# Decoder layer on one core: the Query/key products of seven head pairs as seven half-size products in place of eight, their weights combined by GpSimd

## The chip, the cores and the metric

The kernel runs on one core of one Trainium2 chip. A core has TensorE (PE: matrix products from SBUF into eight PSUM banks; PEld is its loading of the stationary operand), VectorE (DVE), ScalarE (ACT), GpSimd (POOL), and SyncE (SP), which here issues nearly all DMAs. Each engine runs its own list of instructions in order; semaphores order them against each other. The metric is the device time of one execution in microseconds (us), lower is better.

## The reference: what is computed

One decoder layer on x of shape (8, 112, 512), so 896 tokens of width 512, in float32. The change concerns the first block, causal self-attention with 16 heads of width 128:

```python
q = jnp.einsum('bsd,hed->bhse', x, W_Q)
k = jnp.einsum('bsd,hed->bhse', x, W_K)
v = jnp.einsum('bsd,hed->bhse', x, W_V)
scores = jnp.einsum('bhse,bhme->bhsm', q, k) * scale
scores = jnp.where(causal, -1e9, scores)
z = jnp.einsum('bhsm,bhme->bhse', softmax(scores), v)
out = jnp.einsum('bhse,hde->bsd', z, W_O)      # x = layernorm(x + out)
```

After it come a gated linear cross-attention over a context of (8, 375, 512), with weights Wkv, Wq, Wg and Wo, and a mixture of eight experts (two per token), each with a layer norm behind it.

## The kernel before

**Arithmetic.** Each large float32 product is made of three passes in the type fp32r (`PASSES`): an operand is split into a high half, which ScalarE rounds (`split_hi`, L1169), and a low half, which VectorE subtracts (`split_lo`, L1510), and high x high, high x low and low x high are added in a PSUM bank. `products` (L323) issues 3 matmuls per block of 128 of the inner dimension, so 12 for the width of 512.

**Attention.** The 16 heads are worked off as 8 pairs p = 0 to 7. The first pair's Q and K are made by `proj_first` (L664) while x and the weights arrive. The later seven are made by `proj(p)`: for Q and K, each of two heads and two halves of the tokens (512 and 384 columns), 12 matmuls, alternating between banks 1 and 0; ScalarE copies each result out (`qk_evac`) to qT or kT. qT is ordered by batch (7 x 112 tokens, then the eighth batch's tokens in pieces of 16), and xT and kT by tiles of 128 columns, 112 of one batch and 16 of the eighth. The order on TensorE in a round p of the loop is written out by hand:

```python
for p in range(NP_ - 1):
    scores(p)                  # L641: 32 small matmuls into banks 2 to 5
    if p >= 1:
        out_proj(p - 1)        # L323, w_o: 7 tiles of 6 matmuls
    proj(p + 1)                # L323, w_qkv
    ...                        # transposes (L723), V products, values (L737)
```

The last round, p = 7, has the same scores and output projection, and behind them the first context products `ctx_k(0)`, `ctx_v(0)` (L323, w_kv,cT). On VectorE a round is: `mask(p)` (L1557 and L1561, on the scores of four groups), `add_out(p - 1)` (L1544, seven adds of a bank into acc; TensorE's tile n >= 4 waits for add n - 4 of the same call), `wo_low(p)`, `divide(p)`, the low halves of a pair two ahead (`w_low`), copies of transposes, V and z, and z's low halves. On ScalarE: `exps(p)` (L1211, sixteen of 112 x 112), `wo_high(p)` (waits for the last output tile, since w_o has one buffer), `qk_evac`, `w_high`, and `z_high` (L1221). w_qkv has two buffers. Pairs 5 and 6 also round the first two batches of the context (`c_high`, `c_low`; `ctx_k(0)` waits for the first `c_low`), and w_kv (`kv_high`, `kv_low`); its load waits for the V products of pair 6 (`v_mm`). SyncE issues the loads in a written-out order too, each behind a wait until its buffer is free.

GpSimd has no work in the attention stage; later it makes reciprocal roots, the product pr = gl x sg of the experts (L557) and indirect DMAs.

## Time and profile before

| | us |
|---|---|
| median of 3 runs | 837.08 (836.7 to 837.89) |
| profiled execution, first to last instruction | 835.1 |
| PE busy | 820.7 (98%) |
| DVE busy | 483.5 (58%) |
| ACT busy | 316.9 (38%) |
| POOL busy | 110.4 (13%) |
| mean granted TensorE clock | 0.991 of full |

The profiled execution's own time is its span of 835.1; between it and the median lie 2.0 us. Matmuls are pipelined, so the duration printed for a group of them runs a little past the start of the next group; from one start to the next is what a group takes. Rows of a timeline merge like instructions that follow each other (x96), and a bracket at the end tells how long the engine had been idle and what released it; a row without a bracket had no idle time ahead of it. Consecutive instructions of VectorE and ScalarE overlap by about 0.1 us.

### The profile page before, as it was taken

To read this page: it belongs to the slowest core of one execution; us is meant where nothing else is said; L and a number is where in the kernel's file an instruction comes from. 1 tells how busy PE (TensorE), PEld (TensorE's weight loads), DVE (VectorE), ACT (ScalarE), POOL (GpSimd) and SP (SyncE) were. 2 spreads that over 40 slices of the span, in tenths; PEclk is the share of its full clock that TensorE was granted. 3 is DMA by queue.
4 is the path that set the end of the run, shared out by engine and by line. 5 is a ranking of instruction groups with operands and counts; after the bars stand their busy time and mean duration, and the time that the engine had idled before them with its cause. 6 is when DMAs were issued, how large, how long until landed. Compare 5 with 4: busy or idle time off the path is not lost.

```text
span 835.1 us, 12689 instructions
## 1 busy us (share of the span) xinstructions
PE 820.7 (98%) x4909; PEld 727.6 (87%) x4909; DVE 483.5 (58%) x935; ACT 316.9 (38%) x713; POOL 110.4 (13%) x98
## 2 busy tenths in 40 slices
PE   9999999999999999999999999999998999999996
PEld 7999898989999898988889888888876988888884
DVE  4536445363636455384962234545578788777775
ACT  4543324242433324352344212122134365555534
POOL 0000000000000000000100000101123245555542
PEclk9999999999999999999999999999997999999998
DMA  9990734615030003003110011110056856666346
GB/s 315 336 342 13 221 127 145 199 54 156 7 101 7 26 4 129 2 6 138 54 38 0 1 38 38 63 38 27 26 227 236 260 187 202 207 200 173 66 85 191
DMA packets 36414, 97.83 MB, mean 117 GB/s; under 512 B 7112, under 2 KB 9672, under 8 KB 33664
## 3 DMA queue, kind: packets, MB, share of 16 engines
q1 hardware_dynamic: 32592, 88.73, 31.9%
q0 software_dynamic: 3760, 8.26, 4.6%
q8 instruction: 40, 0.66, 0.3%
q14 instruction: 22, 0.18, 0.1%
HBM read 64.14 MB, written 31.92 MB: 115 GB/s over the span
## 4 chain that ended last, share of the span: by engine, by line
PE 94%; DVE 3%; issue 1%; ACT 1%; DMA 0%; POOL 0%; POOLq 0%; DVEq 0%
PE bank L323 72%; PE bank L737 3%; PE bank L641 3%; PE bank L771 3%; PE bank L664 2%; PE bank L832 2%; PE bank L1083 2%; PE bank L723 1%; PE bank L1041 1%; PE bank L809 1%; PE bank L1030 1%; PE bank L858 1%; DVE w_gu L1510 0%; DMA raw_x<-in_x_t_dram 0%; PE bank L818 0%
## 5 line engine op out<-in xcount | busy, mean ns | idle before, releaser
L323 PE MATMUL bank<-w_kv,cT 128*125 128x512 f32 x576 | 143.5, 400 | 0.0
L323 PE MATMUL bank<-xT,w_qkv 128*128 128x512 f32 (+1 forms) x672 | 137.5, 365 | 0.0
L323 PEld LDWEIGHTS bank<-xT,w_qkv 128*128 128x128 f32 x672 | 122.1, 188 | 14.7
L323 PEld LDWEIGHTS bank<-w_kv,cT 128*125 128x125 f32 x576 | 104.1, 186 | 23.7
L323 PE MATMUL bank<-x_g,w_gu 128*128 128x288 f32 x768 | 107.5, 297 | 0.6 <-DVE x_g L1510 0.5
L323 PEld LDWEIGHTS bank<-x_g,w_gu 128*128 128x128 f32 x768 | 103.4, 188 | 2.3 <-issue 1.6
L527 POOL TENSOR_TENSOR ln_rs<-ln_ve,half 128x1 f32<-128x1 f32 (+2 forms) x16 | 11.5, 723 | 615.6 <-DVE ln_ve L1639 603.5
L323 PE MATMUL bank<-w_o,zT 128*128 128x512 f32 x336 | 78.7, 392 | 0.0
L323 PE MATMUL bank<-w_qkv,xT 128*128 128x256 f32 x588 | 77.3, 287 | 0.0
L323 PEld LDWEIGHTS bank<-w_o,zT 128*128 128x128 f32 x336 | 62.4, 188 | 12.7
L323 PEld LDWEIGHTS bank<-w_qkv,xT 128*128 128x128 f32 x588 | 72.2, 191 | 0.0
L1510 DVE TENSOR_TENSOR w_qkv<-raw_w,w_qkv 128x1024 fp32r<-128x1024 f32 x21 | 25.7, 1224 | 56.6 <-ACT w_qkv L1169 56.6
L1211 ACT ACTIVATE prob<-prob,neg_max 112x112 f32<-112x112 f32 x128 | 47.8, 375 | 21.6 <-DVE neg_max L1561 21.6
L1238 ACT ACTIVATE relu_c<-bank 125x512 f32<-125x512 f32 x24 | 14.3, 597 | 108.6 <-PE bank L323 108.6
L1221 ACT CAST zT<-bank 128x448 fp32r<-128x448 f32 x32 | 17.0, 533 | 92.6 <-PE bank L737 92.6
L323 PE MATMUL bank<-w_dn,hT 128*128 128x512 f32 (+1 forms) x204 | 49.6, 395 | 0.0
L1510 DVE TENSOR_TENSOR w_gu<-raw_gu,w_gu 128x1024 fp32r<-128x1024 f32 x32 | 49.1, 1542 | 0.0
L574 POOL DMA_INDIRECT y_acc<-y,meta x21 | 39.2, 1867 | 38.5 <-DMA y_acc<-y,meta 24.9
L1605 DVE SCALAR_TENSOR_TENSOR phi_k<-exp_c,relu_c 125x512 f32<-125x512 f32 x24 | 16.6, 690 | 47.9 <-ACT exp_c L1239 47.9
L323 PEld LDWEIGHTS bank<-w_dn,hT 128*128 128x128 f32 (+1 forms) x204 | 36.5, 183 | 8.7
L1544 DVE TENSOR_TENSOR acc<-acc,bank 128x512 f32<-128x512 f32 x49 | 32.8, 683 | 18.0 <-PE bank L323 18.0
L1533 DVE COPY V<-bank 128x512 f32<-128x512 f32 (+1 forms) x32 | 20.0, 624 | 39.7 <-PE bank L323 39.7
(183 smaller groups left out, 1233.9 us busy)
## 6 DMA issues: line engine op xcount, KB each, us to landing
x_rows<-blank SPq DMA_DIRECT2D x9, 2084.0 KB, 16.6
raw_gu<-in_w_gu_dram SPq DMA_DIRECT2D x8, 2048.0 KB, 8.0
raw_w<-in_w_qkv_dram SPq DMA_DIRECT2D x22, 512.0 KB, 9.3
raw_dn<-in_w_down_dram SPq DMA_DIRECT2D x8, 1024.0 KB, 5.8
raw_c<-in_ctx_t_dram SPq DMA_DIRECT2D x8, 750.0 KB, 4.4
raw_o<-in_w_o_dram SPq DMA_DIRECT2D x8, 512.0 KB, 4.4
xg<-x_rows SPq DMA_DIRECT2D x7, 512.0 KB, 6.6
raw_kv<-in_w_kv_dram SPq DMA_DIRECT2D x2, 1024.0 KB, 6.7
```

What stands on the lines that cost most here:

```text
L323: last = nc.tensor.matmul(mm_out, lhs(a, k), rhs(b, k), start=(k == 0 and i == 0), stop=(k == n - 1 and i == 2))
L574: nc.gpsimd.indirect_dma_start(y_acc, bass.IndirectOffsetOnAxis(ap=number(k, rows).bitcast(U32), axis=0), y[0:rows, slot(k), :], None, bou ...
L641: mm = nc.tensor.matmul(banks[2 + g][0:S, j * S:(j + 1) * S], qT[:, h, (hf * BH + j) * S:(hf * BH + j + 1) * S], batch_of(kT[:, h], hf * B ...
L664: mm = nc.tensor.matmul(banks[j][:, half_in(hf)], w_first[:, part, a, k, h * E:(h + 1) * E], xT[:, b, k, half_of(hf)], start=(k == 0 and i ...
L737: mm = nc.tensor.matmul(banks[6 + g % 2][:, j * S:(j + 1) * S], V[0:S, p % 2, hf * BH + j, h * E:(h + 1) * E], probT[0:S, g % 2, j, :], st ...
L771: mm = nc.tensor.matmul(banks[4 + g // 2][:, (g % 2) * G1:(g % 2 + 1) * G1], phi_k[0:CM, n % 3, g * P:(g + 1) * P], v_c[0:CM, n % 3, g, :] ...
L832: mm = nc.tensor.matmul(bank("wo", n)[:, :], xT[:, a, k, n * P:(n + 1) * P], w_xo[:, b, k, :], start=((a, b, k) == (0, 0, 0)), stop=((a, b ...
L1211: e = nc.scalar.activation(prob[0:S, g, j, :], prob[0:S, g, j, :], ACT.Exp, bias=neg_max[0:S, i:i + 1], scale=-1.0, accum_out=exp_sum[0:S, ...
L1221: nc.scalar.copy(zT[:, 0, h, hf * HALF:(hf + 1) * HALF], banks[6 + g % 2][:, 0:HALF])\
L1510: return nc.vector.tensor_tensor(dst, src, bits(hi), ALU.subtract)
L1533: nc.vector.tensor_copy(V[:, p % 2, 2 * j:2 * j + n, :], banks[(1 + j) % 2][:, 0:n * 2 * E].rearrange("p (a c) -> p a c", a=n))\
L1544: nc.vector.tensor_tensor(acc[:, n, :], acc[:, n, :], banks[OUT_BANK[n]][:, :], ALU.add)\
```

## The change

Strassen's identity is used for the product of the stacked weights [Q; K] of one head with x. The inner dimension is cut in two (rows `top`, `low`: 256 each), and the columns in two (`near`, `far`: 64 of each tile of 128). The four quarter results are then sums of seven products of half size in place of eight. A product (`part`) is 2 blocks x 3 passes = 6 matmuls of 448 columns into one bank. Its left operand is a quarter of the weights or a combination of quarters, its right operand a quarter of x (`near(xT)`, `far(xT)`) or a combination (x_c, four of them).

- VectorE makes x's four combinations once, at the start (`x_combine`, seven subtractions, 3584 elements in each partition), and x_c is split like other operands (`xc_high`, `xc_low`: 1792 elements, twice each).
- GpSimd makes the weights' four combinations for each pair (`qk_combine`, each of 512 elements in a partition), in one buffer, behind the last product of the pair before.
- The weights are now one buffer w_qk of seven left operands; the high and low halves of a pair come in four pieces of 1024, 512, 1024 and 1024 elements, and w_v apart, in one buffer too.
- `proj_head` replaces `proj`. A head uses four banks; three are re-used within it: ScalarE copies a partial sum out (`part_copy`), TensorE adds more products in the same bank, and VectorE adds the bank to what was copied (`head_add`, three a head).
- The loads of w_kv and of context batch 0 wait for the last `part` of pair 7 (`part_mm`), since they share the memory of x_c and w_qk. The context's high and low halves move to the last round.
- acc is loaded on the constants' semaphore; w_g's load also waits for w_q's high half.

The diff, cut to its core:

```diff
-            def weights_in(p):
-                for j in range(3):
-                    if p == 1:
-                        sp.wait_ge(m["w0_lo"], len(FIRST))
-                    else:
-                        sp.wait_ge(m["w_lo"], 3 * (p - 2) + j + 1)
-                    sp.dma_start(raw_w[:, j], t["w_qkv"][p, :, j]).then_inc(in_w[j], 16)
-
-            weights_in(1)
+            def qk_weights_in(p):
+                if p == 1:
+                    sp.wait_ge(m["w_lo"], len(FIRST) - 1)
+                else:
+                    sp.wait_ge(m["w_lo"], len(FIRST) + 4 * (p - 1))
+                for j in range(2):
+                    sp.dma_start(raw_w[:, j], t["w_qkv"][p, :, j]).then_inc(in_qk, 16)
+
...
+            sp.wait_ge(m["w_lo"], len(FIRST) + 4 * (NP_ - 1))
+            sp.wait_ge(m["wv_lo"], NP_ - 1)
+            sp.dma_start(raw_c[1], t["ctx_t"][1]).then_inc(in_c[1], 16)
+            sp.wait_ge(m["part_mm"], 14 * (NP_ - 1))
             sp.dma_start(raw_kv[:, 0:2], t["w_kv"][:, 0:2]).then_inc(in_kv[0], 16)
             sp.dma_start(raw_kv[:, 2:4], t["w_kv"][:, 2:4]).then_inc(in_kv[1], 16)
+            sp.dma_start(raw_c[0], t["ctx_t"][0]).then_inc(in_c[0], 16)
...
+            def qk_combine(p, i):
+                dst, a, b, op = ((raw_qk[:, 6:8], raw_w[:, 1, 0:2], raw_w[:, 1, 2:4], ALU.add),
+                                 (raw_qk[:, 10:12], raw_w[:, 0, 0:2], raw_w[:, 1, 0:2], ALU.subtract),
+                                 (raw_qk[:, 8:10], raw_qk[:, 6:8], raw_w[:, 0, 0:2], ALU.subtract),
+                                 (raw_qk[:, 12:14], raw_w[:, 0, 2:4], raw_qk[:, 8:10], ALU.subtract))[i]
+                if i == 0:
+                    pool.wait_ge(in_qk, 32 * p)
+                    pool.wait_ge(m["combined"], 4 * p)
+                    if p >= 2:
+                        pool.wait_ge(m["part_mm"], 14 * (p - 1))
+                if i >= 2:
+                    pool.wait_ge(m["combined"], 4 * p + (1, 3)[i - 2])
+                nc.gpsimd.tensor_tensor(dst, a, b, op).then_inc(m["combined"], 1)
+
...
-            def proj(p):
-                w = w_qkv[p % 2]
-                for j in range(8):
-                    part, h, hf = j // 4, (j // 2) % 2, j % 2
-                    if j % 4 == 0:
-                        pe.wait_ge(m["w_lo"], 3 * (p - 1) + part + 1)
-                    if j < 2 and p >= 2:
-                        pe.wait_ge(m["o_add"], NT * (p - 2) + NT - 1)
-                    if j < 2 and p == 1:
+            def part(mm_out, block, rhs, first):
+                for kk in range(2):
+                    for i, (a, b) in enumerate(PASSES):
+                        mm = nc.tensor.matmul(mm_out[:, 0:HALF], block(a, kk), rhs(b, kk), start=(first and kk + i == 0),
+                                              stop=(kk == 1 and i == 2), skip_group_check=True)
+                mm.then_inc(m["part_mm"], 1)
+
+            def proj_head(p, h):
+                u, v, w, z = ((7, 0, 1, 6), (3, 5, 4, 2))[h]
+                parts, lows = 4 * (2 * (p - 1) + h), len(FIRST) + 4 * (p - 1)
+
+                def of(i):
+                    return lambda a, kk: w_qk[:, a, 2 * i + kk, h * E:(h + 1) * E]
+
+                def made(i):
+                    return lambda b, kk: x_c[:, b, 2 * i + kk, :]
+
+                def free_of(k):
+                    if h:
+                        pe.wait_ge(m["masked"], 4 * p)
+                    elif p >= 2:
+                        pe.wait_ge(m["o_add"], NT * (p - 2) + k)
+                    else:
                         pe.wait_ge(m["v_out"], 4)
-                    if j >= 2:
-                        pe.wait_ge(m["qk_out"], 8 * p + j - 1)
-                    products(banks[(1 + j) % 2][:, half_in(hf)], lambda a, k: w[part][:, a, k, h * E:(h + 1) * E],
-                             lambda b, k: xT[:, b, k, half_of(hf)], KC).then_inc(m["q_mm"], 1)
+
+                if h == 0:
+                    pe.wait_ge(m["w_lo"], lows + 1)
+                free_of(4)
+                part(banks[u], of(0), lambda b, kk: near(xT[:, b, kk, :]), True)
+                if h == 0:
+                    pe.wait_ge(m["w_lo"], lows + 3)
+                    if p == 1:
+                        pe.wait_ge(m["x_lo"], KC + 1)
+                free_of(5)
+                part(banks[v], of(3), made(0), True)
+                free_of(6)
+                part(banks[w], of(1), lambda b, kk: near(xT[:, b, 2 + kk, :]), True)
+                if h == 0 and p == 1:
+                    pe.wait_ge(m["x_lo"], KC + 2)
+                pe.wait_ge(m["part_out"], parts + 1)
+                part(banks[u], of(4), made(2), False)
+                if h == 0:
+                    pe.wait_ge(m["w_lo"], lows + 4)
+                pe.wait_ge(m["part_out"], parts + 2)
+                part(banks[v], of(6), lambda b, kk: far(xT[:, b, 2 + kk, :]), False)
+                free_of(7)
+                part(banks[z], of(2), made(3), True)
+                pe.wait_ge(m["part_out"], parts + 3)
+                part(banks[u], of(5), made(1), False)
 
...
+            def part_copy(p, h, i):
+                n = 14 * (p - 1) + 7 * h
+                act.wait_ge(m["part_mm"], n + (1, 2, 4, 6)[i])
+                if h == 0 and i == 0:
+                    act.wait_ge(m["s_mm"], 4 * p)
+                src = banks[((7, 0, 7, 6), (3, 5, 3, 2))[h][i]][:, 0:HALF].rearrange("p (n c) -> p n c", n=NT)
+                own_q, last_q = batches_of(qT[:, h])
+                if i == 0:
+                    c = nc.scalar.copy(own_q[:, :, 0:P // 2], src)
+                elif i == 1:
+                    c = nc.scalar.copy(far(kT[:, h]), src)
+                elif i == 2:
+                    nc.scalar.copy(own_q[:, :, P // 2:S], src[:, :, 0:S - P // 2])
+                    c = nc.scalar.copy(last_q, src[:, :, S - P // 2:P // 2])
+                else:
+                    c = nc.scalar.copy(near(kT[:, h]), src)
+                c.then_inc(m["part_out"], 1)
 
...
+            def x_combine():
+                gap = S - P // 2
+                own = raw_x[:, :, 0:NT * S].rearrange("p k (n c) -> p k n c", c=S)
+                last = raw_x[:, :, NT * S:T].rearrange("p k (n c) -> p k n c", c=PART)
+                made = raw_xc.rearrange("p (i k) (n c) -> p i k n c", i=4, n=NT)
+                t1, t3, t2, t4 = (made[:, i] for i in range(4))
+                top, low = slice(0, 2), slice(2, 4)
+
+                def less(dst, a, b):
+                    return nc.vector.tensor_tensor(dst, a, b, ALU.subtract)
+
+                less(t1[:, :, :, 0:gap], own[:, top, :, P // 2:S], own[:, top, :, 0:gap])
+                less(t1[:, :, :, gap:P // 2], last[:, top], own[:, top, :, gap:P // 2]).then_inc(m["combined"], 1)
+                less(t3[:, :, :, 0:gap], own[:, low, :, P // 2:S], own[:, top, :, P // 2:S])
+                less(t3[:, :, :, gap:P // 2], last[:, low], last[:, top]).then_inc(m["combined"], 1)
+                dve.wait_ge(m["combined"], 1)
+                less(t2[:, :, :, 0:gap], own[:, low, :, P // 2:S], t1[:, :, :, 0:gap])
+                less(t2[:, :, :, gap:P // 2], last[:, low], t1[:, :, :, gap:P // 2]).then_inc(m["combined"], 1)
+                dve.wait_ge(m["combined"], 3)
+                less(t4, own[:, low, :, 0:P // 2], t2).then_inc(m["combined"], 1)
+
...
+            def head_add(p, h, i):
+                u, v, w = ((7, 0, 1), (3, 5, 4))[h]
+                n, c = 14 * (p - 1) + 7 * h, 4 * (2 * (p - 1) + h)
+                own_q, last_q = batches_of(qT[:, h])
+
+                def tiled(k):
+                    return banks[k][:, 0:HALF].rearrange("p (n c) -> p n c", n=NT)
+
+                dve.wait_ge(m["part_mm"], n + (3, 5, 7)[i])
+                dve.wait_ge(m["part_out"], c + (1, 3, 4)[i])
+                if i == 0:
+                    last = nc.vector.tensor_tensor(own_q[:, :, 0:P // 2], own_q[:, :, 0:P // 2], tiled(w), ALU.add)
+                elif i == 1:
+                    far_q = own_q[:, :, P // 2:S]
+                    nc.vector.tensor_tensor(far_q, far_q, tiled(v)[:, :, 0:S - P // 2], ALU.add)
+                    last = nc.vector.tensor_tensor(last_q, last_q, tiled(v)[:, :, S - P // 2:P // 2], ALU.add)
+                else:
+                    k = kT[:, h].rearrange("p (n s c) -> p s n c", s=2, c=P // 2)
+                    last = nc.vector.tensor_tensor(k, k, tiled(u).unsqueeze(1).to_broadcast([P, 2, NT, P // 2]),
+                                                   ALU.add)
+                last.then_inc(m["qk_out"], 1)
 
...
                     add_out(p - 1)
                     wo_low(p)
-                divide(p)
-                if p + 2 < NP_:
-                    for j in range(3):
-                        w_low(p + 2, j)
-                if p + 3 >= NP_:
-                    c_low(p + 3 - NP_)
+                if p:
+                    divide(p)
+                for i in range(3):
+                    head_add(p + 1, 0, i)
+                if p == 0:
+                    divide(p)
+                v_weights_low(p + 1)
+                for i in range(3):
+                    head_add(p + 1, 1, i)
                 prob_turned(p, 0)
                 prob_turned(p, 1)
                 for g in range(4):
                     v_evac(p + 1, g)
                     z_low(p, g)
-                    if p + 2 == NP_ and g in (1, 2):
-                        kv_low(g - 1)
+                    if p + 2 < NP_ and g == 1:
+                        qk_weights_low(p + 2, 0)
+                    if p + 2 < NP_ and g == 2:
+                        qk_weights_low(p + 2, 1)
+                    if p + 2 == NP_ and g >= 2:
+                        kv_low(g - 2)
                     if g < 2:
                         prob_turned(p, g + 2)
+                if p + 2 < NP_:
+                    qk_weights_low(p + 2, 2)
+                    qk_weights_low(p + 2, 3)
             p = NP_ - 1
             mask(p)
             nc.vector.memset(v_c[:, :, :, P:G1], 1.0).then_inc(m["ones_col"], 1)
             add_out(p - 1)
             wo_low(p)
+            c_low(0)
+            c_low(1)
```

**VectorE, from the last values of a round to the output projection's adds.** The names: zT is the output of `values`, w_qk the new weights' buffer, raw_qk GpSimd's combinations. In the changed kernel:

```order
L1638 TENSOR_TENSOR w_qk<-raw_w,w_qk 128x512
L1720 COPY V<-bank 128x256
L1638 TENSOR_TENSOR zT<-bank,zT 128x448
L1638 TENSOR_TENSOR w_qk<-raw_qk,w_qk 128x1024 x2
L1742 SCALAR_TENSOR_TENSOR prob<-bank,causal 112x448
L1746 TENSOR_REDUCE neg_max<-prob 112x4
```

and in the kernel before:

```order
L1533 COPY V<-bank 128x256
L1510 TENSOR_TENSOR zT<-bank,zT 128x448
L1557 SCALAR_TENSOR_TENSOR prob<-bank,causal 112x448
L1561 TENSOR_REDUCE neg_max<-prob 112x4
```

Two low halves of 1024 elements have come between z's last low half and the mask, and with it the adds behind the mask.

**VectorE, the last round, behind the mask.** In the changed kernel:

```order
L1729 TENSOR_TENSOR acc<-acc,bank 128x512 x3
L1638 TENSOR_TENSOR w_o<-raw_o,w_o 128x1024
L1638 TENSOR_TENSOR cT_58<-raw_c_60,cT_58 128x1500
L1638 TENSOR_TENSOR cT_59<-raw_c_61,cT_59 128x1500
L2061 MEMSET raw_dnb 128x512
```

and before:

```order
L1544 TENSOR_TENSOR acc<-acc,bank 128x512 x3
L1510 TENSOR_TENSOR w_o<-raw_o,w_o 128x1024
L1862 MEMSET raw_dnb 128x512
L1568 RECIPROCAL exp_inv<-exp_sum 112x16
```

The two low halves of the context, cT, stood in earlier rounds and now stand behind w_o's.

**TensorE, behind the output projection of a round.** In the changed kernel, for one head:

```order
L329 MATMUL bank<-w_o,zT 128x512 x42
L728 MATMUL bank<-xT,w_qk 128x448 x6
L728 MATMUL bank<-x_c,w_qk 128x448 x6
L728 MATMUL bank<-xT,w_qk 128x448 x6
L728 MATMUL bank<-x_c,w_qk 128x448 x6
L728 MATMUL bank<-xT,w_qk 128x448 x6
L728 MATMUL bank<-x_c,w_qk 128x448 x12
```

and before, for both heads' Q:

```order
L323 MATMUL bank<-w_o,zT 128x512 x42
L323 MATMUL bank<-xT,w_qkv_52 128x512 x12
L323 MATMUL bank<-xT,w_qkv_52 128x384 x12
L323 MATMUL bank<-xT,w_qkv_52 128x512 x12
L323 MATMUL bank<-xT,w_qkv_52 128x384 x12
```

Blocks of 12 matmuls of two widths have become parts of 6 of one width, 42 a head for Q and K together.

## Rows read from the trace of the kernel before

**Rows 1.** The page: span, the chain that ended last, a DMA issue
```profile
span 835.1 us, 12689 instructions
...
PE 94%; DVE 3%; issue 1%; ACT 1%; DMA 0%; POOL 0%; POOLq 0%; DVEq 0%
...
raw_kv<-in_w_kv_dram SPq DMA_DIRECT2D x2, 1024.0 KB, 6.7
```

**Rows 2.** Timeline, third round: start us, us, engine line operation [idle before <-releaser]
```profile
120.70 3.31 PE L641 MATMUL bank<-kT,qT 128*112 128x112 f32 x32
...
122.01 0.61 DVE L1557 SCALAR_TENSOR_TENSOR prob<-bank,causal 112x448 f32<-112x448 f32 x1
...
123.78 9.81 PE L323 MATMUL bank<-w_o,zT 128*128 128x512 f32 x42
...
126.75 1.28 DVE L1544 TENSOR_TENSOR acc<-acc,bank 128x512 f32<-128x512 f32 x2
...
133.43 19.63 PE L323 MATMUL bank<-xT,w_qkv 128*128 128x512 f32 x96
...
152.90 0.93 PE L723 MATMUL bank<-ident,prob 112*112 112x112 f32 x8
...
161.79 0.53 ACT L1221 CAST zT<-bank 128x448 fp32r<-128x448 f32 x1 [3.62 <-PE bank L737]
...
168.07 3.31 PE L641 MATMUL bank<-kT,qT 128*112 128x112 f32 x32
```

**Rows 3.** Timeline of TensorE, the later products with w_q and w_g
```profile
429.57 17.06 PE L323 MATMUL bank<-xT,w_q 128*128 128x448 f32 x84
446.46 19.36 PE L323 MATMUL bank<-xT,w_g 128*128 128x448 f32 x96
```

**Rows 4.** Timeline, the first pair's end and the first round
```profile
17.00 1.23 DVE L1510 TENSOR_TENSOR w_o<-raw_o,w_o 128x1024 fp32r<-128x1024 f32 x1 [1.21 <-ACT w_o L1169]
...
21.47 0.53 ACT L1200 COPY qT<-bank 128x448 f32<-128x448 f32 x1 [4.51 <-PE bank L664]
...
25.47 10.23 PE L323 MATMUL bank<-w_first,xT 128*128 128x256 f32 x84
...
36.60 0.61 DVE L1557 SCALAR_TENSOR_TENSOR prob<-bank,causal 112x448 f32<-112x448 f32 x1
...
37.90 0.39 ACT L1211 ACTIVATE prob<-prob,neg_max 112x112 f32<-112x112 f32 x1 [9.46 <-DVE neg_max L1561]
...
38.61 19.71 PE L323 MATMUL bank<-xT,w_qkv 128*128 128x512 f32 x96
```

**Rows 5.** Timeline, the last round
```profile
358.84 0.61 DVE L1557 SCALAR_TENSOR_TENSOR prob<-bank,causal 112x448 f32<-112x448 f32 x1
...
360.62 9.81 PE L323 MATMUL bank<-w_o,zT 128*128 128x512 f32 x42
...
363.63 1.23 DVE L1544 TENSOR_TENSOR acc<-acc,bank 128x512 f32<-128x512 f32 x2
...
370.26 3.42 PE L323 MATMUL bank<-w_kv,cT 128*125 128x512 f32 x14
...
370.52 1.05 ACT L1169 CAST w_o<-raw_o 128x1024 fp32r<-128x1024 f32 x1 [4.30 <-PE bank L323]
371.60 1.23 DVE L1510 TENSOR_TENSOR w_o<-raw_o,w_o 128x1024 fp32r<-128x1024 f32 x1 [0.45 <-ACT w_o L1169]
```

**Rows 6.** Groups by line and shape: count | busy us, mean ns | idle before us
```profile
L1510 DVE TENSOR_TENSOR w_gu<-raw_gu,w_gu 128x1024 fp32r<-128x1024 f32 x32 | 49.1, 1542 | 0.0
...
L1510 DVE TENSOR_TENSOR cT<-raw_c,cT 128x1500 fp32r<-128x1500 f32 x8 | 13.7, 1717 | 19.8 <-ACT cT L1169 19.8
...
L1169 ACT CAST cT<-raw_c 128x1500 fp32r<-128x1500 f32 x8 | 11.6, 1446 | 0.0
```

**Rows 7.** The tile pr on GpSimd: duration ns least/median/most, starts
```profile
L557 POOL TENSOR_TENSOR pr<-gl,sg x32: 817/902/1667, 651.6 to 806.6; 128x288 f32<-128x288 f32 x32
```

**Rows 8.** Stretch: us, busy PE PEld DVE ACT POOL, granted clock, DMA, GB/s
```profile
629.20:639.40 10.20, 7.80 (x24) 5.87 (x24) 9.14 (x38) 3.61 (x6) 5.02 (x4) 0.50 0.72 287
```

201 lines of the change are left out of this document (133 added, 68 removed).

## The prediction

> **What bounds the kernel now.** I read the page first: its chain of work that ended last is 94% TensorE, in a span of 835.1 us [rows 1]. The median of the runs is 837.08 us, 2.0 above that span; I make the sum against the span and carry the difference to the median. Then I read the timeline of one round of the attention stage, which says what the changed stage is limited by. In the third round TensorE starts the scores at 120.70, the output projection at 123.78, the Q/K products at 133.43 and the transposes at 152.90, with no idle time printed in any of these rows [rows 2]. The 96 Q/K products take 152.90 - 133.43 = 19.47 us. A round is 168.07 - 120.70 = 47.37 us. The rounds are alike: the row of 96 products stands seven times, 19.6 to 19.7, once per later pair. VectorE and ScalarE have idle time in brackets in most of their rows. So time taken from TensorE is time of the kernel, as long as no other engine's work becomes the last to arrive.
>
> **TensorE's gain.** For a later pair the change issues 2 heads x 7 parts x 6 = 84 matmuls of 448 columns, where 48 of 512 and 48 of 384 stood. The trace has 84 matmuls of exactly 448 columns in one block, those of w_q, from 429.57 to 446.46: 16.89 us [rows 3]. The weight loads alternate with them as they would here. The gain is 19.47 - 16.89 = 2.58 us a pair, 7 x 2.58 = **18.1 us**. Bounds: the columns alone fell by 12.5%, which on 19.47 would be 2.43 (17.0 in all), and w_g's 96, the row behind, take 19.36 with their tail, 0.2 each, which makes 2.67 a pair or 18.7. Three of the seven parts read xT in pieces of 64 columns, and no row prices such reads for this type; the scores read kT in pieces of 16 for one batch in eight and show no gap, so I take nothing.
>
> **The start: +0.1.** Before, ScalarE began to copy the first Q blocks at 21.47 and TensorE went on to the V products at 25.47, straight from its own work [rows 4]. V needs the first two Q blocks copied. Now ScalarE must first round x_c. VectorE can begin the seven subtractions (3584 elements a partition) when w_o's low half ends at 17.00 + 1.23 = 18.2; at 1717 ns for 1500 elements [rows 6] they take 4.1, with two waits for itself 4.4, to 22.6. The second rounding of 1792 elements takes 1446 x 1792 / 1500 = 1.7, to 24.35, and four copies of Q 1.1 (two of about 0.44 and two of 0.11 to 0.2), to 25.5. V starts about 0.1 later. If the subtractions were 1 us slower, 1.1 later.
> Also at the start, the low halves of w_qk stand between the V copies and the first mask. The third fits before the last V copy, the fourth and the wait behind the third do not: the mask starts at about 38.1 instead of 36.60 [rows 4]. Part 4 of the first head needs a copy that ScalarE makes behind the first four exps: 38.1 + 1.3 (mask and maximum, as 36.60 to 37.90) + 1.5 + 0.6 = 41.5 (0.39 for each of four exps as at 37.90, overlapping a little). TensorE reaches part 4 at 38.61 + 0.1 + 18 x 0.201 = 42.3. This costs nothing, with 0.8 to spare.
>
> **Every round from the second: +0.5 each.** Here a stall arises that the idle VectorE does not cover. In each of rounds 2 to 7 the two low halves of the combined weights (1024 elements each, 1.23 as w_o's [rows 5], 1.14 from start to start since neighbours overlap by 0.09) now stand directly ahead of the mask. The mask moves from 122.01 to 124.29, and the first add of the output projection, which began at 126.75, to 129.03, and it ends 0.69 later (two take 1.28 with the overlap), at 129.72 [rows 2]. Queued behind it is what TensorE waits for: the fifth tile of the output projection takes a bank that this add frees. A tile takes (133.43 - 123.78) / 7 = 1.38, so the fifth is due at 123.78 + 4 x 1.38 = 129.29. It waits 0.43, and with the passing of the semaphore 0.5. The next adds follow every 0.6, faster than tiles, so nothing more is lost. Six rounds give **+3.0**. Ends: 0 if VectorE overlaps a little more, 6 x 1 = 6 if either low half itself is late. The rest of what VectorE gets (six adds a pair, v_w's low half) falls beside 17 us of products, where before it idled.
>
> **The last round: +4.3.** Before, the context's low halves were made in pairs 5 and 6, and the first product with w_kv followed the output projection at once, at 370.26 [rows 5]. Now both stand behind w_o's low half, and that can't move: it waits for w_o's high half, which waits for the last output product (370.52 on ScalarE, 371.60 on VectorE). So c_low(0) starts at 371.60 + 1.14 = 372.74, takes 1.72 [rows 6] and ends at 374.46; TensorE starts at about 374.55, **4.3** later. ScalarE's part, c_high(0), is ahead of the exps and done long before. In this round a w_kv low half moves behind the last z, so the mask starts some 1.5 later than at 358.84; the first add then ends at 363.63 + 1.5 + 0.69 = 365.8, the fifth tile is due at 360.62 + 5.5 = 366.1, and nothing is lost. Behind it VectorE's division for the last pair moves with TensorE, which has 24 products of 512 columns (5.5 us at 1.38 for six) ahead of needing it.
> The loads of w_kv are now issued at the end of the last Q/K products, 15.2 us before the last round (152.90 to 168.07 is the same stretch). They land 6.7 after issue [rows 1], the context behind them perhaps 4 later; ScalarE wants the first behind the third z, about 13 after the issue (one V block behind the second z's 9.4), and the last after 19. Hidden, with 5 to spare; without this cover each late us would be one of TensorE's.
>
> **GpSimd: nothing.** Its four combinations of 512 elements follow the last product of a pair. Its only like rows are 288 elements in 0.817 to 1.667 us, median 0.902 [rows 7], so a combination takes 1.5 to 3.0, I take 1.6 (the median, scaled), four 6.4. ScalarE wants the third when it has copied the second z, at 161.79 + 0.53 - 152.90 = 9.4 after the products [rows 2], and the fourth one z later. The Trainium skill (GPSIMD Engine Reference, "Performance versus the Vector engine") speaks against this placing: plain elementwise arithmetic belongs on VectorE, which does it twice as fast. From its 4497 ns for 2048 elements I estimate 1.1 us each; on VectorE the four would be about 0.6 each by that, but they would then stand in the queue that the six stalls come from. The rows' price hides either way.
>
> **Sum.** -18.1 + 0.1 + 3.0 + 4.3 = -10.7: span 824.4, median **826.4 us**, 1.3% faster.
>
> **The rivals.**
> *The clock falls in the new wait.* The last round gets 4.3 us in which TensorE has nothing. The only low stretch after the start, 629.2 to 639.4, has a granted clock of 0.50, that is 1.2 GHz, and TensorE busy for only 7.80 of its 10.20 us [rows 8]. If the clock falls, products of w_kv run at half speed until it is granted again. Were that stretch repeated with dense work it would cost at most 5.1; less, if dense work brings the clock back sooner, and I take 2.5. Time: 829, up to 831.5. Against it: the wait is short and stands between dense work. The Trainium skill (TensorE: Matmul & The Clock Gate, "Why this matters for your kernels") warns that an idle gap between bursts of matmuls sends the engine back to its lower level; by that rule this rival is the case. The trace shows a fall only after several short gaps, not after one of 4 us.
> *The waits are not there.* If the output projection's stall vanishes (0.43 is close to what I can read from overlaps) the time is 826.4 - 3.0 = 823.4.
> *GpSimd is late, and the kernel slower.* If a combination takes d, the fourth ends 0.25 + 4d after the products. From there to the first add are 1.05 + 0.5 + 0.6 (high half, z and its low half) + 2.3 + 4.7 + 0.7 = 9.9, and the fifth tile is due 15.2 + 8.6 = 23.8 after the products: each round loses more once 4d passes 14, at d = 3.5 us, and the kernel is slower than before from d = 4.0 (1.8 more in each of six rounds against 10.7). At d = 5 it loses 6 x 6 = 36: 862. The slowest row scaled, 3.0, does not reach it. Weak, unless VectorE's two-input work holds GpSimd up: w_gu's low halves took 1542 ns beside a working GpSimd for the same 1024 elements that take 1.23 us elsewhere [rows 5, 6], so they do disturb each other.
> *The pieces of 64 columns are slow.* 36 of 84 matmuls a pair, 252 in all. At 20 ns each it is +5: 831.5; it would need 42 ns each to eat the gain.
>
> **How the numbers follow.** As forecast (824.5 to 828): 0.51. Clock falls (828 to 831.5): 0.24. Waits smaller (822 to 824.5): 0.11. Slow pieces, or late parts of a us or so a round (829 to 835): 0.06. GpSimd or another engine late enough to eat the gain or more: 0.08, of which 0.03 ends within 0.2% and 0.05 slower. A range of 822.8 to 831.5 leaves out about 0.16. Faster by more than 0.2%, which is about what can be told from no change: 0.92; within it 0.03; slower 0.05.
>
> **What would show it.** Right: a round's products take 16.9 us; an idle of about 0.5 before TensorE's output tiles, released by VectorE's acc adds, in six rounds; one wait of about 4.3 before the first w_kv product, released by cT's low half; rounds of 45.3 instead of 47.4; granted clock still 1.0 after that wait. Wrong: GpSimd's combinations over 3.5 us, ScalarE's w_qk rows with idle time put down to GpSimd; waits inside the seven parts for ScalarE's copies; low clock near 365.

## The result, and the profile after

The changed kernel takes 830.47 us in the median of 4 runs (828.57 to 832.38), the kernel before 837.06 beside it; the ratio is 0.9921, 95% interval 0.9904 to 0.9937. It is 0.8% faster, 6.6 us, where 10.7 were forecast. The profiled execution is the one of 830.49, with a span of 828.5 us.

The waits of TensorE come first, since the forecast says where new ones should be. Columns: engine and line, released by what, us in total, times, longest.

```profile
PE bank L329 <- DVE cT L1638: 4.1, 1, 4.1
PE bank L974 <- DVE idle L1998: 1.6, 1, 1.6
PE bank L945 <- DVE chosen L1934: 1.5, 1, 1.5
PE bank L329 <- DVE acc L1729: 1.5, 6, 0.2
```

The first and the fourth row are new: one wait of 4.1 for cT's low half, and six for the adds. The other two were there before.

The third round on TensorE and VectorE, with the answers to [rows 2]:

```profile
116.96 3.31 PE L680 MATMUL bank<-kT,qT 128*112 128x112 f32 x32
118.26 2.35 DVE L1638 TENSOR_TENSOR w_qk<-raw_qk,w_qk 128x1024 fp32r<-128x1024 f32 x2
120.03 5.73 PE L329 MATMUL bank<-w_o,zT 128*128 128x512 f32 x24
120.53 0.62 DVE L1742 SCALAR_TENSOR_TENSOR prob<-bank,causal 112x448 f32<-112x448 f32 x1
125.27 3.11 DVE L1729 TENSOR_TENSOR acc<-acc,bank 128x512 f32<-128x512 f32 x5
126.00 4.37 PE L329 MATMUL bank<-w_o,zT 128*128 128x512 f32 x18 [0.24 <-DVE acc L1729]
130.21 1.37 PE L728 MATMUL bank<-xT,w_qk 128*128 128x448 f32 x6
...
147.23 0.93 PE L798 MATMUL bank<-ident,prob 112*112 112x112 f32 x8
...
162.40 3.31 PE L680 MATMUL bank<-kT,qT 128*112 128x112 f32 x32
```

The fourteen parts take 147.23 - 130.21 = 17.02 us where 96 products took 19.47. The two low halves stand ahead of the mask (118.26), the first add starts at 125.27, and the last 18 output products (tiles five to seven) wait. The printed idle, 0.24, is only a part of it: the seven tiles take 130.21 - 120.03 = 10.18 from start to end, before 133.43 - 123.78 = 9.65, so 0.53. A round is 162.40 - 116.96 = 45.44, before 47.37.

The last round, which answers to [rows 5]:

```profile
347.31 9.81 PE L329 MATMUL bank<-w_o,zT 128*128 128x512 f32 x42
...
358.29 1.22 DVE L1638 TENSOR_TENSOR w_o<-raw_o,w_o 128x1024 fp32r<-128x1024 f32 x1
359.43 3.35 DVE L1638 TENSOR_TENSOR cT<-raw_c,cT 128x1500 fp32r<-128x1500 f32 x2
361.20 7.42 PE L329 MATMUL bank<-w_kv,cT 128*125 128x512 f32 x24 [4.08 <-DVE cT L1638]
368.45 0.93 PE L798 MATMUL bank<-ident,prob 112*112 112x112 f32 x8
```

And the same two rows of the kernel before, which its own section does not show as far as this:

```profile
370.26 5.76 PE L323 MATMUL bank<-w_kv,cT 128*125 128x512 f32 x24
375.86 0.93 PE L723 MATMUL bank<-ident,prob 112*112 112x112 f32 x8
```

The context's first product starts 361.20 - 347.31 = 13.89 behind the first output product, before 370.26 - 360.62 = 9.64: the wait is worth 4.25. And the 24 products that follow take 7.25 in place of 5.60. The granted clock of such stretches says why (columns: stretch, us, busy PE, PEld, DVE, ACT, POOL with counts, granted clock, DMA share, GB/s):

```profile
357.10:361.20 4.10, 0.02 (x2) 0.01 (x1) 4.10 (x6) 2.39 (x2) 0.00 (x0) 1.00 0.00 0
361.20:366.00 4.80, 4.80 (x14) 3.76 (x15) 4.40 (x7) 0.15 (x1) 0.00 (x0) 0.64 0.00 0
366.00:370.00 4.00, 4.00 (x24) 3.29 (x23) 2.04 (x4) 0.93 (x2) 0.00 (x0) 1.00 0.00 0
```

TensorE has nothing for 4.1 us at full clock; then, with work again, the mean granted clock of 4.8 us is 0.64, a fall to the lower level (1.2 GHz) for most of it, and it is back by 366. That is the first rival of the prediction, and the median of 830.47 lies in the range that it gave for it, 828 to 831.5, not in the 824.5 to 828 of the forecast itself.

The account, from starts of TensorE's groups in the two profiled executions:

| piece | forecast | measured |
|---|---|---|
| start, to the first head product (38.61, now 39.23) | +0.1 | +0.6 |
| seven pairs, 7 x (19.47 - 17.02) | -18.1 | -17.15 |
| waits for the adds, six rounds | +3.0 | +3.2 |
| wait before w_kv's product | +4.3 | +4.25 |
| the 24 products behind it at low clock | 0 | +1.65 |
| everything behind 368.45 (before 375.86) | 0 | +0.8 |
| span | -10.7 | -6.6 |

The 3.2 is what is left of the stretch from the first head product to the last scores: 357.54 - 38.61 = 318.93 before, 344.23 - 39.23 = 305.00 now, 13.93 less, where the products alone give 17.15.

### The profile page after: what moved, and what is told of

It is laid out like the page before. It is cut to its first block, busy times and chain, and to the rows that moved or that the text cites. A ratio compares the mean times of both kernels' runs of the same rounds, so it can differ in the third digit from the quotient of the medians.

```text
span 828.5 us, 12661 instructions
## 1 busy us (share of the span) xinstructions
PE 808.2 (98%) x4825; PEld 717.4 (87%) x4825; DVE 533.6 (64%) x1014; ACT 330.1 (40%) x715; POOL 149.5 (18%) x126
## 4 chain that ended last, share of the span: by engine, by line
PE 84%; DVE 8%; issue 3%; DMA 2%; ACT 1%; POOL 0%; SPq 0%; POOLq 0%; DVEq 0%; ACTq 0%
PE bank L329 51%; PE bank L728 14%; PE bank L814 3%; PE bank L848 3%; PE bank L703 2%; PE bank L909 2%; DVE prob L1742 2%; DVE w_qk L1638 2%; PE bank L798 1%; PE bank L1161 1%; PE bank L1119 1%; DVE acc L1729 1%; PE bank L886 1%; DMA acc<-y_acc 1%; PE bank L935 1%
## 5 line engine op out<-in xcount | busy, mean ns | idle before, releaser
L329 PE MATMUL bank<-w_v,xT 128*128 128x256 f32 x672 | 87.5, 286 | 0.0
L329 PEld LDWEIGHTS bank<-w_v,xT 128*128 128x128 f32 x672 | 82.4, 191 | 0.0
L329 PE MATMUL bank<-w_o,zT 128*128 128x512 f32 x336 | 80.5, 395 | 1.5 <-DVE acc L1729 1.5
L329 PEld LDWEIGHTS bank<-w_o,zT 128*128 128x128 f32 x336 | 62.0, 188 | 16.4 <-DVE acc L1729 4.0
L728 PE MATMUL bank<-x_c,w_qk 128*128 128x448 f32 x336 | 75.0, 365 | 0.0
L728 PEld LDWEIGHTS bank<-x_c,w_qk 128*128 128x128 f32 x336 | 63.1, 188 | 5.0
L570 POOL TENSOR_TENSOR raw_qk<-raw_w 128x512 f32<-128x512 f32 x14 | 20.2, 1463 | 248.2 <-PE bank L728 227.1
L728 PE MATMUL bank<-xT,w_qk 128*128 128x448 f32 x252 | 57.9, 365 | 0.0
L728 PEld LDWEIGHTS bank<-xT,w_qk 128*128 128x128 f32 x252 | 47.3, 188 | 3.9
L1790 DVE SCALAR_TENSOR_TENSOR phi_k<-exp_c,relu_c 125x512 f32<-125x512 f32 x24 | 16.6, 691 | 49.5 <-ACT exp_c L1348 49.5
L1638 DVE TENSOR_TENSOR w_gu<-raw_gu,w_gu 128x1024 fp32r<-128x1024 f32 x32 | 47.0, 1477 | 0.0
L593 POOL TENSOR_TENSOR pr<-gl,sg 128x288 f32<-128x288 f32 x32 | 34.1, 1098 | 55.1 <-ACT sg L1535 54.7
```

The lines of the kernel that those rows point to most:

```text
L329: last = nc.tensor.matmul(mm_out, lhs(a, k), rhs(b, k), start=(k == 0 and i == 0), stop=(k == n - 1 and i == 2))
L570: nc.gpsimd.tensor_tensor(dst, a, b, op).then_inc(m["combined"], 1)
L593: nc.gpsimd.tensor_tensor(pr[:, q % 2], gl[:, q % 2], sg[:, q % 2], ALU.mult)\
L728: mm = nc.tensor.matmul(mm_out[:, 0:HALF], block(a, kk), rhs(b, kk), start=(first and kk + i == 0), stop=(kk == 1 and i == 2), skip_group_ ...
L1638: return nc.vector.tensor_tensor(dst, src, bits(hi), ALU.subtract)
L1790: nc.vector.scalar_tensor_tensor(phi_k[0:CM, n % 3, :], exp_c[0:CM, n % 2, :], 1.0, relu_c[0:CM, n % 2, :], ALU.min, ALU.add).then_inc(m[" ...
```

## The experiments

Three theories stood behind these runs: both waits come from where an instruction stands in VectorE's queue; the fall of the clock comes from TensorE's idling; and the rest of the miss is the pace of the products. All kernels change the changed kernel unless it is said otherwise, and an interval belongs to the ratio to the kernel before, run beside them. The executions of the changed kernel spread from 828.57 to 832.38, so a stretch of the traces tells small differences better than the medians do.

**The mask first.** The last two low halves of the combined weights go behind the fourth add.

```diff
                     if p + 2 == NP_ and n in (1, 3):
                         kv_low(2 + n // 2)
+                    if p + 2 < NP_ and n == 3:
+                        qk_weights_low(p + 2, 2)
+                        qk_weights_low(p + 2, 3)
...
-                if p + 2 < NP_:
-                    qk_weights_low(p + 2, 2)
-                    qk_weights_low(p + 2, 3)
             p = NP_ - 1
```

> The changed kernel with one thing moved: VectorE makes the low halves of the last two sets of combined weights behind the fourth add of the output projection, not ahead of the mask. Theory (the mask and with it the first add is late because of them): the wait of TensorE before the fifth output tile (0.53 us a round) goes, 6 x 0.53 = 3.2 us, time 827.3. The wait before the context's first product and the low clock behind it stay. Rival 1 (the wait had another cause, a bank or ScalarE): 830.5. Rival 2 (the products now wait for these low halves, which end about 3 us before the output tiles do, or for the later adds): slower than 830.5.

Measured: 827.65 (827.26 to 828.23), 0.9888 of the kernel before, interval 0.9873 to 0.9903. The list of waits has no row for acc's adds any more, and the wait for cT is still 4.1. The median is 2.8 lower; in the trace the stretch from the first head product to the last scores takes 341.29 - 39.57 = 301.72 in place of 305.00, so all of the 3.2 is back, and the cause is the place ahead of the mask.

**The context early.** The two buffers change places, so that batch 0 has the one that is free before the last Q/K products. Its load, its high half and its low half move with it; the diff is cut.

```diff
-        cT = [r(f"cT{s}", 26112 + 3000 * s, (KC, SC)) for s in range(2)]
+        cT = [r(f"cT{s}", 29112 - 3000 * s, (KC, SC)) for s in range(2)]
...
+                    elif g == 0:
+                        c_high(0)
                     z_high(p, g)
...
-            c_high(0)
             exps(p)
...
+                    if p + 2 == NP_ and g == 1:
+                        c_low(0)
...
             wo_low(p)
-            c_low(0)
             c_low(1)
```

> The changed kernel with the two buffers of the context exchanged, so that batch 0 lies in the one that is free early; its high half stands ahead of the last pair's first z on ScalarE and its low half behind the second z on VectorE, in place of behind w_o's low half. Theory (4.1 us of waiting and 1.65 us of products at half clock, both from that place in the queue): the wait shrinks to what VectorE's adds still ask for, about 0.7, the clock stays at 1.0 near 365, and the time falls by 3.4 + 1.65 = 5.0 to 825.4. Rival 1 (the fall of the clock is chance, or comes from elsewhere, such as the stalls of 0.5): the wait goes but the low stretch stays, 827.1. Rival 2 (the load or the high half is late where it now stands and holds up the z of the last pair): above 827.

Measured: 825.33 (824.55 to 826.95), ratio 0.9855, interval 0.9840 to 0.9870. TensorE in its last round:

```profile
347.42 9.81 PE L329 MATMUL bank<-w_o,zT 128*128 128x512 f32 x42
358.04 5.85 PE L329 MATMUL bank<-w_kv,cT 128*125 128x512 f32 x24 [0.81 <-DVE acc L1730]
363.72 0.93 PE L798 MATMUL bank<-ident,prob 112*112 112x112 f32 x8
```

The wait is 0.81 and has another releaser: the sixth add, which had been hidden behind the longer wait. The 24 products are back to 363.72 - 358.04 = 5.68, so the clock did not fall.

**Both.** The two edits above in one kernel.

> The two moves before this one together. Theory (they are independent): 830.5 - 3.2 - 5.0 = 822.3. Rival (VectorE is full in the last round, so one move gives back what the other gains): 824 to 825.

Measured: 821.44 (820.88 to 821.89), ratio 0.9809, interval 0.9795 to 0.9822. Alone the moves gave 2.8 and 5.1, which is 7.9, and together they give 9.0. The 1.1 more is within the spread of the executions: by the stretches of its trace the kernel gains 3.3 before the last scores (301.71), 3.27 in the wait (354.68 - 344.06 = 10.62 in place of 13.89) and 1.61 in the 24 products (360.32 - 354.68 = 5.64), 8.2 in all. The moves don't disturb each other.

**Work in the wait.** TensorE gets 14 products that nobody reads, in the bank that the context's first product overwrites.

```diff
-                if c == 0:
-                    pe.wait_ge(m["c_lo"], b + 1)
...
                 o = take(late, "ck", n)
+                if n == 0:
+                    for _ in range(14):
+                        nc.tensor.matmul(o[:, :], w_kv[:, 0, 0, 0:P], w_kv[:, 0, 0, 0:D], start=True, stop=True)
+                if c == 0:
+                    pe.wait_ge(m["c_lo"], b + 1)
```

> The changed kernel with 14 extra products of 512 columns that TensorE does in the last round's wait (their result is overwritten), about 3.2 us of the 4.1. The wait for the low half of cT stays as long, TensorE only isn't idle in it. Theory (the clock falls because TensorE idles there): granted clock 1.0 throughout, w_kv's first 24 products in 5.6 in place of 7.25 us, time 830.5 - 1.65 = 828.8. Rival (the clock falls for another reason, or by chance): 830.5, with the low stretch as before.

Measured: 828.97 (828.80 to 830.31), ratio 0.9901, interval 0.9886 to 0.9916. Timeline and stretches of this kernel:

```profile
357.82 3.44 PE L827 MATMUL bank<-w_kv 128*128 128x512 f32 x14 [0.80 <-DVE acc L1732]
361.10 5.84 PE L329 MATMUL bank<-w_kv,cT 128*125 128x512 f32 x24
366.77 0.93 PE L798 MATMUL bank<-ident,prob 112*112 112x112 f32 x8
```

```profile
357.10:361.10 4.00, 3.28 (x15) 2.55 (x15) 4.00 (x5) 2.40 (x2) 0.00 (x0) 1.00 0.00 0
361.10:366.00 4.90, 4.90 (x22) 3.97 (x22) 4.81 (x8) 1.09 (x2) 0.00 (x0) 1.00 0.00 0
```

The product with w_kv starts as late as before, 13.89 behind the output projection (361.10 - 347.21), but the clock is 1.00 and the 24 products take 5.67. Nothing but TensorE's own activity in the wait differs. This separates the price of the wait (4.25) from that of the clock (7.25 - 5.67 = 1.58 in the traces, 1.5 in the medians), and shows that the idling brings the clock down.

**The wait in the kernel before.** Here the kernel before is changed, by the place of two instructions alone.

```diff
-                if p + 3 >= NP_:
-                    c_low(p + 3 - NP_)
                 prob_turned(p, 0)
...
             wo_low(p)
+            c_low(0)
+            c_low(1)
             dve.wait_ge(m["wo_lo"], NP_)
```

> The kernel before with one thing moved: the low halves of the context's first two batches behind w_o's low half in the last round, where the change has them. Theory (this place alone makes the wait and the fall of the clock): a wait of 3.5 to 4.3 us before the first product with w_kv (the mask is 1.5 us earlier here), a low stretch of the clock of about 3.4 us behind it, 1.65 us lost in it: 837 + 5.6 = 842.7. Rival 1 (the clock falls only in company of the other changes): 841. Rival 2 (TensorE waits for VectorE's adds instead): below 840.

Measured: 843.72 (843.62 to 844.54) against 837.44, ratio 1.0077, interval 1.0060 to 1.0093: slower by 6.3. Its first wait of TensorE:

```profile
PE bank L323 <- DVE cT L1510: 4.1, 1, 4.1
```

And the 24 products behind it, as a stretch:

```profile
375.47:382.70 7.23, 7.23 (x24) 5.63 (x25) 5.09 (x8) 1.09 (x2) 0.00 (x0) 0.76 0.01 2
```

They take 7.23 us at a granted clock of 0.76. The place costs both terms without the rest of the change. The 0.4 above 4.25 + 1.65 is no more than the start scatters by (below): in this profile V's products begin 0.96 later than in the one of before.

**A shorter wait, and a longer one.** The first puts cT's first low half ahead of w_o's; the second lets the first product wait for both low halves.

```diff
+            c_low(0)
             wo_low(p)
-            c_low(0)
             c_low(1)
```

```diff
-                    pe.wait_ge(m["c_lo"], b + 1)
+                    pe.wait_ge(m["c_lo"], max(b + 1, 2))
```

> The changed kernel with c T's first low half ahead of w_o's in the last round, so that the wait before w_kv's first product shrinks by 1.14 us, from 4.1 to about 2.9. Theory A (a single wait of 2.9 still brings the clock down): 830.5 - 1.1 = 829.3, with a low stretch near 365. Theory B (a wait of 2.9 is too short for it, as the waits of 1.3 and 1.9 were in half of the rounds where GpSimd was slowed): 830.5 - 1.1 - 1.65 = 827.7, in some of the executions or in all.

> The changed kernel, its first product with w_kv waiting for both low halves of the context in place of the first, so that the wait grows from 4.1 to about 5.7 us. Theory (the fall costs what the products at half speed lose until the clock is back, whatever the wait): 830.5 + 1.6 = 832.1, with a low stretch whose part under products is no longer than now. Rival (a longer wait keeps the clock down longer): above 833.

Measured: 828.83 (826.62 to 829.94), ratio 0.9897, interval 0.9884 to 0.9911, for the shorter; 832.88 (831.81 to 834.38), ratio 0.9950, interval 0.9937 to 0.9964, for the longer. The first product of each:

```profile
359.86 7.39 PE L329 MATMUL bank<-w_kv,cT 128*125 128x512 f32 x24 [2.94 <-DVE cT L1638]
```

```profile
362.31 7.86 PE L329 MATMUL bank<-w_kv,cT 128*125 128x512 f32 x24 [5.71 <-DVE cT L1638]
```

After 2.94 us the 24 products are as slow as after 4.08, 367.09 - 359.86 = 7.23. That is theory A, in the one execution with a profile. Of the five, one has 826.62 and a mean granted clock of 0.994, the others 828.45 to 829.94 with 0.988 to 0.990: this looks like theory B once, but times and means alone don't show it. The longer wait costs 2.4 where 1.6 was expected; its products take 370.00 - 362.31 = 7.69 where they took 7.25, so 0.44 of the difference is a clock that stays down longer under products, and the theory that the fall has one price was too simple.

**GpSimd three times as slow.** Each combination is made three times.

```diff
+                for k in range(2):
+                    nc.gpsimd.tensor_tensor(dst, a, b, op).then_inc(m["again"], 1)
+                    pool.wait_ge(m["again"], 2 * (4 * (p - 1) + i) + k + 1)
                 nc.gpsimd.tensor_tensor(dst, a, b, op).then_inc(m["combined"], 1)
```

> The changed kernel with each of GpSimd's combinations made three times, one behind the other, so that one takes about 4.2 us in place of 1.3. The forecast's bound was that each round loses once a combination takes 3.5. Theory: the fourth is done 17 us behind the products; w_o's products wait about 0.9 for the last z, the first add comes about 3.1 late against the fifth tile where it is 0.5 late now, six rounds lose 2.6 each, and the first pair at the start 3 to 4: 846 to 850. Rival (GpSimd has more slack than was worked out, because ScalarE and VectorE catch up): within 2 of 830.5.

Measured: 861.89 (860.91 to 862.63), ratio 1.0293, interval 1.0276 to 1.0310. So the slack is finite. A combination made three times takes 4.3 us (four of them 111.86 to 129.08), and the forecast had each round losing from 3.5; one point fits this bound but does not place it. The price expected before the run, 846 to 850, was 12 us too low or more. Waits and rounds:

```profile
PE bank L329 <- DVE acc L1732: 11.1, 6, 1.9
PE bank L329 <- DVE zT L1641: 7.8, 6, 1.3
PE bank L731 <- DVE V L1723: 5.2, 1, 5.2
```

```profile
82.70 5.72 PE L329 MATMUL bank<-w_o,zT 128*128 128x512 f32 x24 [1.29 <-DVE zT L1641]
90.30 4.37 PE L329 MATMUL bank<-w_o,zT 128*128 128x512 f32 x18 [1.88 <-DVE acc L1732]
...
138.91 6.00 PE L329 MATMUL bank<-w_o,zT 128*128 128x512 f32 x18 [1.83 <-DVE acc L1732]
```

From scores to the first head product it is 94.51 - 78.10 = 16.41 a round, against 13.25 in the changed kernel: 3.16 more, six times, 19.0. In the first round the same stretch is 44.41 - 35.87 = 8.54 in place of 3.07, 5.5 more. And the clock fell four times more. The same two waits leave 18 output products at 4.37 in one round and 6.00 in the next, three rounds of six, and behind the wait of 5.2 the first pair's parts take 1.4 longer, together 6.3. The two rounds, by their stretches:

```profile
138.91:144.75 5.84, 5.84 (x19) 4.64 (x20) 3.11 (x5) 1.89 (x11) 0.00 (x0) 0.71 0.00 0
90.30:94.51 4.21, 4.21 (x18) 3.49 (x19) 3.06 (x5) 1.90 (x11) 0.00 (x0) 1.00 0.00 0
```

In two of the three rounds the fourteen parts behind take 17.34 in place of 17.02 as well, with a granted clock of 1.00 (147 to 163); this 0.6 stays open. 19.0 + 5.5 + 6.3 + 0.6 = 31.4, less 0.9 by which this execution's start and later stages are shorter, is 30.5, and the span grew by 858.9 - 828.5 = 30.4.

**Whole rows in place of 64-column pieces.** Three parts read xT in one piece; the first of them:

```diff
-                part(banks[u], of(0), lambda b, kk: near(xT[:, b, kk, :]), True)
+                part(banks[u], of(0), lambda b, kk: xT[:, b, kk, 0:HALF], True)
```

> The changed kernel with the three parts that read xT in pieces of 64 columns reading 448 columns in one piece in their place, so Q and K are not those of the reference (this part of the computation is changed). Theory (the pieces cost nothing; the 0.13 us a pair over w_q's pace is the same in all seven parts): a part takes 1.215 us as before, time 830.5. Rival (the pieces are the cause): the three parts fall to 1.206 or less, a pair to 16.9, and the time by up to 0.9 us to 829.6.

Measured: a head's parts start as far apart as before, and a pair takes 17.02.

```profile
84.60:101.62 17.02, 17.02 (x86) 15.73 (x85) 9.06 (x15) 6.39 (x12) 0.00 (x0) 1.00 0.37 124
```

The pieces cost nothing. The kernel's time, 1309.53 us, says nothing of it. Its Q and K are not those of the reference, and with them the rounds for crowded experts, which the other kernels skip, run:

```profile
PE bank L1119 <- DMA more_w<-x_rows: 183.6, 8, 24.5
```

**VectorE in GpSimd's place.** To the kernel with both moves: for pairs 2 to 7 VectorE makes the combinations; dve_combine holds the four operations of qk_combine.

```diff
-            for p in range(1, NP_):
-                for i in range(4):
-                    qk_combine(p, i)
+            for i in range(4):
+                qk_combine(1, i)
...
                     z_low(p, g)
+                    if p + 2 < NP_ and g == 0:
+                        dve_combine(p + 2)
```

> The kernel with both moves (821.4), and the four combinations of pairs 2 to 7 made by VectorE behind the first z's low half instead of by GpSimd. Theory (VectorE idles there, and the mask is no longer late): each takes 0.68 in place of 1.3 us on GpSimd, no wait of TensorE changes, time within 1 us of 821.4. Rival (2.7 us more in VectorE's queue make the copies of V or probT late): TensorE waits for them in each round, 0.5 to 2 each, 824 to 834.

Measured: 821.78 (820.89 to 822.81), ratio 0.9812, interval 0.9796 to 0.9829, the same as with GpSimd. One group of the combinations on VectorE here, then one of those on GpSimd in the changed kernel:

```profile
L1693 DVE TENSOR_TENSOR raw_qk<-raw_w 128x512 f32<-128x512 f32 x12 | 7.7, 682 | 0.0
```

```profile
L570 POOL TENSOR_TENSOR raw_qk<-raw_qk,raw_w 128x512 f32<-128x512 f32 x7 | 9.1, 1294 | 0.0
```

**The last wait.** To the kernel with both moves: each quarter of w_kv is split one place earlier.

```diff
-                    if p + 2 == NP_ and n in (1, 3):
-                        kv_low(2 + n // 2)
+                    if p + 2 == NP_ and n == 1:
+                        kv_low(3)
...
-                    if p + 2 == NP_ and g >= 2:
-                        kv_low(g - 2)
+                    if p + 2 == NP_ and g >= 1:
+                        kv_low(g - 1)
```

> The kernel with both moves (821.4), and each quarter of w_kv split one place earlier (the first behind the second z in place of the third, the third behind the last z in place of the second add). Theory (VectorE's work of 1.14 us too much between the mask and the sixth add makes the last 0.8 us of waiting in the last round): that wait goes, 820.6. Rival (the loads of w_kv or the copies of V and probT are late at the earlier place): TensorE waits in the last pair's z, 822 or more.

Measured: 820.83 (820.47 to 823.31), ratio 0.9811, interval 0.9798 to 0.9825. No row of VectorE's acc or cT is left in TensorE's waits ahead of the context:

```profile
344.04 9.81 PE L329 MATMUL bank<-w_o,zT 128*128 128x512 f32 x42
353.69 5.72 PE L329 MATMUL bank<-w_kv,cT 128*125 128x512 f32 x24
```

The profile shows the 0.8 gone, the times can't tell this kernel from the one with both moves. Either is about 9 us, 1.1%, faster than the changed kernel and 1.9% faster than the kernel before.

## Why the prediction was right, and where it was not

**TensorE's gain** was the right term, over-sized by 0.13 us a pair. The forecast took w_q's pace, 16.89 for 84 matmuls; in the changed kernel w_q's own run takes 16.90 again and the parts 17.02. All seven parts are slower alike, those that read x_c too, and whole rows don't change it. The bound from the columns alone, 17.0 in all, was the better one (17.15). What makes the 1.5 ns a matmul is open.

**The start** was forecast at +0.1 and shows +0.6, but this is not the x_c work: no wait stands ahead of V's products. The first six matmuls, which only warm the engine, ended at 6.21 where they ended at 5.48, and the projection took 20.2 in place of 19.7: the pace of the products rises later (from 6.40 to 7.00 three of them run, before five). The granted clock printed for these stretches is 1.00 in both, so what holds them back is not shown. V's products start at 25.53 in the profile of the longer wait, 0.06 later than before, and at 26.43 in the moved-context version of the kernel before, which has none of the new work. In two kernels where w_o's data came later (rounded at 16.4 and 16.6, here 15.6) V did wait 0.6 for the copies of Q: the chain that the forecast laid out, with no slack to spare. In the kernel with VectorE's combinations w_o's data came at 16.4 too and V did not wait, since TensorE was itself late.

**The six waits** were right in place, releaser and size (0.53 for 0.5), and so was the **wait of the last round** (4.25 for 4.3). One thing was hidden in it: the prediction had nothing lost to the adds in that round, and this is so for the output tiles, but the first w_kv product needs six adds too and would have waited 0.8 for them.

**The clock** is the step that failed. The prediction left it at 1.0, with a chance of 0.24 for a fall, on the ground that the trace before shows a fall only after several short gaps, in its only low stretch after the start. It has one more, at its end. TensorE is busy without a gap from 760 to its last product, which ends at about 827.4, and nothing follows:

```profile
826.00:830.00 4.00, 1.39 (x7) 0.81 (x5) 3.39 (x12) 3.55 (x9) 2.11 (x4) 1.00 0.36 135
830.00:832.00 2.00, 0.00 (x0) 0.00 (x0) 1.50 (x6) 1.17 (x2) 0.85 (x1) 0.66 0.71 267
832.00:835.10 3.10, 0.00 (x0) 0.00 (x0) 0.03 (x1) 0.00 (x0) 0.00 (x0) 0.50 0.66 246
```

The clock fell between 830 and 832, in one gap behind dense work. It costs nothing there, as no product follows, but it is the case that the prediction took to be missing. In the changed kernel the profiled execution shows the fall, at a price of 1.65, and a low clock near 365 was one of the prediction's own signs of being wrong. The mean granted clock of its four executions is 0.988, 0.987, 0.987 and 0.991; the last is also the fastest, 828.57, so perhaps not every execution has the fall. Filling the wait removes it, putting the wait into the kernel before brings it. The rule of the Trainium skill that the prediction cited and set aside (TensorE: Matmul & The Clock Gate, "Why this matters for your kernels": an idle gap between bursts of matmuls sends the engine back) agrees with every profiled execution that had a wait of 2.9 us or more; the waits of 0.5 and 0.8 in this stage brought no fall in any. In the kernel with the slower GpSimd waits of 1.3 and 1.9 brought some. The size was over-estimated, though: 2.5 was taken, 1.65 measured.

**GpSimd** costs nothing, as forecast: 1.3 us a combination for the 1.6 taken, but for the first two at the start (4.91 together), and 0.8 us of ScalarE's time in all spent waiting for it. The Trainium skill, which the prediction cited against the placing (GPSIMD Engine Reference, "Performance versus the Vector engine"), is right about the engines: 1294 ns against 682, 1.9 times. It makes no difference to the time, since both hide.

**The later stages** lose 0.8 against the profile of before, by 0.4 before the first gathered rows and small pieces elsewhere. From the start of the transposes behind w_kv's products to the end there are 460.05 us here, 459.24 before, 459.6 and 461.2 with both moves and with the context early: scatter between executions.

So of the 4.1 us by which the forecast was too low, 1.65 is the clock, 0.95 the pace, 0.2 the waits, and 1.3 the start and the later stages, which scatter by as much between executions.

## What to carry to other kernels

A wait that is new on the bounding engine can have two prices, the idle time and what the clock takes from the work behind it; here 4.25 and 1.65. When a change moves work in the queue of an engine that is half idle, look for the instruction behind it for which the bound waits: two short moves in VectorE's queue were worth more than the change itself, 9.0 against 6.6 us. Before a rival is set aside because the trace has no case of it, search the whole trace, its end too. And behind each wait that is removed, look for the next condition of the same instruction.

## What the runs showed of the hardware that was not expected

The same pair of waits, 1.3 and 1.9 us with 24 products between, brought the clock down in three rounds of six, and the wait of 2.9 in the profiled execution and, to judge by the times, not in one of the other four. What decides it at such lengths is not shown. It did not cost more for a wait of 4.1 than for one of 2.9 (7.25 and 7.23 us for the 24 products), but did for one of 5.7 (7.69).

GpSimd and VectorE can hold each other up when both read two tensors. At the start of the changed kernel GpSimd's first two combinations run beside VectorE's low halves of x_c:

```profile
22.19 5.06 DVE L1638 TENSOR_TENSOR x_c<-raw_xc,x_c 128x1792 fp32r<-128x1792 f32 x2
...
23.48 4.91 POOL L570 TENSOR_TENSOR raw_qk<-raw_w 128x512 f32<-128x512 f32 x2 [21.05 <-DMA raw_w<-in_w_qkv_dram]
```

```profile
L1638 DVE TENSOR_TENSOR x_c<-raw_xc,x_c x2: 2021/2572/3122, 22.2 to 24.1; 128x1792 fp32r<-128x1792 f32 x2
```

The two combinations take 4.91 together, in later rounds 2.55. Of the two low halves one takes 2.02 us and one 3.12. In the kernel with the shorter wait GpSimd began 2 us later, at 25.46, and both took 2.02:

```profile
L1638 DVE TENSOR_TENSOR x_c<-raw_xc,x_c x2: 2018/2018/2018, 22.9 to 24.8; 128x1792 fp32r<-128x1792 f32 x2
```

It is not always both that lose. There GpSimd alone did (3.80 for its two), and a little later in the changed kernel VectorE alone: its first low half of w_qk (1024 elements, at 29.77) took 2.35 beside a combination of 1.31, where the same shape takes 1.22 elsewhere.
